# A new order of TensorE's attention work, weight loads issued after the image, and a later GpSimd start in an eight-core kernel

## The chip, the cores and the metric

The program runs on the eight cores of one Trainium2 chip, all with the same code and each with two of the sixteen images (its batch elements 0 and 1). No core talks to another. The time is device microseconds of the slowest core. Inside a core, TensorE (PE; its weight loads are shown as PEld), VectorE (DVE), ScalarE (ACT), GpSimd (POOL) and SyncE (SP, which here only issues DMAs) each run their own list of instructions in order and wait for each other by semaphores.

## The reference

`x` is 16 images of 96 channels and 16 by 16 pixels. Cut to what matters:

```python
x = _L0_conv_ref(x, ...)             # masked conv, then a scan over the 16 rows (an LSTM cell with a
                                     # width-3 conv of the hidden state), a 1x1 skip conv, x + skip
x = x + _L1_conv_ref(_gn(x), Vv, Vh) # group norm; y = Av^T x Ah, A a product of 16 reflections
t = _to_tokens(x)                    # 256 tokens of 96 channels per image
t = t + _L2_attn_ref(_ln_t(t), ...)  # causal attention, 6 heads of 16
t = t + _L2_ffn_ref(_ln_t(t), ...)   # 4 experts of 384, the best two weighted by a softmax gate
t = t + _L3_attn_ref(_ln_t(t), ...)  # causal attention again, other weights
t = t + _L3_ffn_ref(_ln_t(t), ...)   # experts again
```

## The kernel before, in words

**Stages.** A core first runs the 16 rows of the scan, one after the other: per row, gate products on PE (`hidden_gates`, L579), sigmoids on ACT (L384 to L390), cell update on DVE (L1103, L1106), tanh on ACT (L392), the new hidden row on DVE (L1118). PE computes the image's part of four rows ahead (`input_gates`, L561 and L563). Between, DVE builds the reflections' product, whose squares and scaled vectors GpSimd makes (L319 to L325). Then come group norm and the spatial map, and two layers of attention and experts.

**Order.** No scheduler is at work: what each engine does, and when it waits, is written out by hand in one block per engine. In the layers the two images are staggered: batch 1's attention runs into the start of batch 0's experts, and batch 0's next attention begins inside batch 1's experts. Matrix products on fp32 data are split in a rounded and a low part (`xh`, `xl`, `qkv_high`, `qkv_low`, `w1_high`, `w1_low`); DVE and ACT make these parts.

**Attention of a layer `l` and batch `b`.** `transpose_tokens` (L687) puts the normed tokens (`ln_x`) across; ACT or DVE rounds them to `xh` (`round_tokens` L433 on ACT, `round_here` L1179 on DVE); DVE takes the rest (`split_tokens`, L1184); `project_qk` (L699 to L703) and `project_v` (L720 to L722) follow. `scores` (L737 to L746) goes pair of heads by pair, for the row maxima only, which DVE reduces (`reduce_scores`, L1196) and gathers (`make_shift`, L1203). `transpose_shift` (L755) brings the maxima back. `shifted_scores` (L776 to L792) computes the scores again, transposed: products and masks first, then in L792 the product that subtracts the maxima, which needs ACT's copy of them (`copy_shift`, L453). ACT takes the exponentials (L457), `weighted_values` (L801) multiplies by V, ACT copies (`copy_pv`, L462), `transpose_pv` (L811), DVE normalises (L1209, L1213), `transpose_heads` (L817), ACT copies (`copy_heads`, L467), `project_heads` (L823), and DVE adds the result to the tokens (L1220) and norms them.

**Experts.** `start_experts` issues the first `expert_hidden` (L848 to L852), the gate's products and the second `expert_hidden`; then 12 steps of `expert_out` (L867, with a bias product L863 at each expert's start), with a pair of `expert_hidden` ahead of every even step. DVE adds an expert's output after its third step (`add_expert`, L1281). `round_b2` and `split_b2` (L1054, L1059) prepare the biases on DVE.

**Idle products.** `keep_warm(at, n, columns)` (L544) issues `n` products of zeros into a bank that is free; nothing reads them.

**Banks.** PSUM has eight banks, four per batch element; `own_bank(b, k)` is bank `4 b + k`. `shifted_bank` says where a pair's transposed scores go.

**Loads.** SP issues them at the start, without any wait: two parts of `lstm_w` (252 KB each), two of `ws_mid` (48 and 36 KB), then `const` (762 KB), and for each layer `att_w` (432 KB) and `ffn_w` (1544 KB). ACT's queue carries the image (192 KB) and the reflection vectors (34 KB). PE starts on the first row when the image and the masked first part of `lstm_w` (L998) are there; `hidden_gates` of row 1 needs the second part and `ws_mid`. ACT rounds the weights in the rows of the scan, from row 3 on.

## Time and profile before

| | |
|---|---|
| median of 3 runs | 144.61 us (144.47 to 144.77) |
| the profiled execution | 144.98 us |
| its span, slowest core (core 7) | 143.2 us; the other cores 141.7 to 142.4 us |
| busy share of the span | PE 94%, DVE 65%, ACT 56%, POOL 14% |
| granted TensorE clock | 1.00 on all cores |

The span runs from the first to the last instruction of the slowest core; 1.8 us of the execution's time lie outside it. The profile's times count from the span's start.

### The profile page before, as it was taken

How to read it: one execution, taken by the hardware profiler on the slowest of the kernel's cores; microseconds unless marked ns; L12 is line 12 of the kernel's file. 1: busy time of each engine (PE TensorE's matmuls, PEld its weight loads, DVE VectorE, ACT ScalarE, POOL GpSimd, SP SyncE). 2: the span in 40 equal slices, each digit the busy share in tenths (PEclk: the TensorE clock that was granted, in tenths of full speed). 3: DMA queues.
4: the chain of work that ended last, by engine and by line, in shares of the span. 5: the costliest groups of instructions: out<-in, count | busy, mean ns of one | idle time of the engine just before them, and what ended most of it. 6: DMA issues, size and time to landing. Idle time of an engine off the chain costs nothing.

```text
span 143.2 us, 3641 instructions; the slowest of 8 cores (141.7 to 143.2 us)
## 1 busy us (share of the span) xinstructions
PE 134.8 (94%) x1417; PEld 111.5 (78%) x1417; DVE 92.4 (65%) x364; ACT 80.1 (56%) x224; POOL 19.9 (14%) x40
## 2 busy tenths in 40 slices
PE   6899999999898999999989999999999998999992
PEld 5577767776565888677789899989677768999991
DVE  3157767758798697594368967798277444843811
ACT  4034647777692748458454455783762765455442
POOL 7812000000013000001311050000100113014000
PEclk9999999999999999999999999999999999999999
DMA  3999991000000000000000000000000000000001
GB/s 82 182 293 310 305 368 52 7 0 5 0 0 0 2 5 0 0 5 0 0 0 5 0 0 2 5 0 2 0 5 0 0 5 0 0 0 5 0 0 55
DMA packets 1632, 6.08 MB, mean 42 GB/s; under 512 B 224, under 2 KB 656, under 8 KB 1360
## 3 DMA queue, kind: packets, MB, share of 16 engines
q1 hardware_dynamic: 1344, 5.58, 12.7%
q10 hardware_dynamic: 272, 0.28, 0.7%
q8 instruction: 11, 0.18, 0.6%
q14 instruction: 5, 0.04, 0.1%
HBM read 5.66 MB, written 0.20 MB: 41 GB/s over the span
## 4 chain that ended last, share of the span: by engine, by line
PE 71%; DVE 15%; ACT 5%; DMA 4%; issue 2%; POOL 1%; DVEq 0%
PE psum L867 14%; PE psum L544 9%; PE psum L848 5%; PE psum L579 5%; PE psum L801 4%; PE psum L852 4%; PE psum L849 4%; DMA image<-in_x 4%; DVE blk_max L1196 3%; PE psum L699 2%; ACT neg_high L442 2%; PE psum L776 2%; PE psum L561 2%; PE psum L737 2%; PE psum L700 1%
## 5 line engine op out<-in xcount | busy, mean ns | idle before, releaser
L544 PE MATMUL psum<-idle 128*128 128x512 f32 (+1 forms) x91 | 29.5, 442 | 1.2 <-DVE idle L991 1.2
L474 ACT ACTIVATE act_h<-psum,ffn_w 128x256 f32<-128x256 f32 x48 | 20.9, 471 | 16.9 <-PE psum L852 16.6
L867 PE MATMUL psum<-ffn_w,act_h 128*128 128x96 f32 x192 | 26.6, 272 | 0.0
L867 PEld LDWEIGHTS psum<-ffn_w,act_h 128*128 128x128 f32 x192 | 24.3, 191 | 0.1
L544 PEld LDWEIGHTS psum<-idle 128*128 128x128 f32 x91 | 16.9, 205 | 5.8 <-issue 1.8
L848 PE MATMUL psum<-xh,w_high 128*128 128x256 f32 x48 | 15.8, 329 | 0.3
L852 PE MATMUL psum<-xl,w_high 128*128 128x256 f32 x48 | 13.8, 287 | 0.2 <-DVE xl L1184 0.2
L336 POOL TENSOR_TENSOR ln_rstd<-ln_var,half_neg 128x2 f32<-128x2 f32 x8 | 5.6, 699 | 59.5 <-DVE ln_var L1168 59.2
L849 PE MATMUL psum<-xh,w_low 128*128 128x256 f32 x48 | 13.4, 280 | 0.0
L579 PEld LDWEIGHTS psum<-hid,lstm_w 112*48 112x48 f32 x240 | 9.4, 124 | 4.8 <-DVE hid L1118 4.4
L1196 DVE TENSOR_REDUCE blk_max<-psum 128x6 f32<-128x768 f32 x12 | 11.3, 952 | 2.7 <-PE psum L746 2.7
L442 ACT ACTIVATE neg_high<-psum,const 112x256 fp32r<-112x256 f32 x24 | 9.5, 477 | 4.3 <-PE psum L703 4.2
L457 ACT ACTIVATE probs_T<-psum 128x384 f32<-128x384 f32 x24 | 9.9, 497 | 3.3 <-PE psum L792 3.3
L579 PE MATMUL psum<-hid,lstm_w 112*48 112x32 f32 x240 | 11.2, 211 | 0.7 <-issue 0.3
L1281 DVE SCALAR_TENSOR_TENSOR tok<-psum,gate,tok 128x96 f32<-128x96 f32 x28 | 7.6, 313 | 5.1 <-PE psum L867 4.7
L1189 DVE TENSOR_TENSOR qk_split<-psum,neg_high 112x512 fp32r<-112x512 f32 x12 | 8.1, 689 | 4.0 <-ACT neg_high L442 3.8
L848 PEld LDWEIGHTS psum<-xh,w_high 128*128 128x128 f32 x48 | 9.1, 190 | 1.6 <-issue 1.5
L852 PEld LDWEIGHTS psum<-xl,w_high 128*128 128x128 f32 x48 | 9.0, 188 | 0.6 <-DVE xl L1184 0.4
L849 PEld LDWEIGHTS psum<-xh,w_low 128*128 128x128 f32 x48 | 9.1, 190 | 0.0
L342 POOL TENSOR_TENSOR g_exp<-euler,g_diff 128x8 f32<-128x8 f32 x4 | 6.5, 1636 | 18.4 <-DVE g_diff L1244 18.4
L384 ACT ACTIVATE zero_gf<-psum 112x32 f32<-112x32 f32 x16 | 3.2, 200 | 9.6 <-PE psum L579 5.9
L579 PE MATMUL psum<-hid,ws_mid 112*48 112x32 f32 x120 | 7.9, 209 | 0.0
(182 smaller groups left out, 282.5 us busy)
## 6 DMA issues: line engine op xcount, KB each, us to landing
ffn_w<-in_ffn SPq DMA_DIRECT2D x2, 1544.0 KB, 16.8
att_w<-in_att SPq DMA_DIRECT2D x2, 432.0 KB, 12.3
const<-in_const SPq DMA_DIRECT2D x1, 761.5 KB, 8.1
lstm_w<-in_lstm SPq DMA_DIRECT2D x1, 252.4 KB, 6.0
lstm_w<-in_lstm SPq DMA_DIRECT2D x1, 252.0 KB, 4.4
image<-in_x ACTq DMA_DIRECT2D x1, 192.0 KB, 5.4
out<-out_sb SPq DMA_DIRECT2D x1, 96.0 KB, 1.7
ws_mid<-in_lstm SPq DMA_DIRECT2D x1, 48.0 KB, 5.8
```

The costliest lines, as they stand in the source:

```text
L442: last = nc.scalar.activation(neg_high[:, b, j, a, :], own_bank(b, QK[j])[0:GM, a * T:(a + 1) * T], ACT.Copy, scale=neg)
L457: nc.scalar.activation(probs_T[:, b, h, :], shifted_bank(b, h // 2, h % 2)[:, 0:3 * HALF], ACT.Exp, scale=QK_SCALE[l]).then_inc(exp_done[b ...
L474: nc.scalar.activation(act_h[:, b, i % 4, :], hidden_out(b, i), ACT.Gelu, bias=part(ffn_w[l], FFN_AT, "b1")[:, i:i + 1]).then_inc(gelu_don ...
L544: mm(bank[at][:, 0:n], idle[:, 0:HALF], idle[:, 0:n], start=True, stop=True)
L579: last = mm(gate_out(r, q)[:, :, 0, :], taps[tap][:, q, :], hid[:, r, :, tap:tap + W], start=False, stop=tap == 2, skip_group_check=True)
L848: mm(out, w1_high[l][:, w], xh[:, cols], start=True, stop=False)
L849: mm(out, w1_low[l][:, w], xh[:, cols], start=False, stop=False)
L852: mm(out, w1_high[l][:, w], xl[:, cols], start=False, stop=True).then_inc(h_mm[b], 1)
L867: last = mm(out[:, t, :], act_h[:, b, i % 4, t * HALF:(t + 1) * HALF], part(ffn_w[l], FFN_AT, "w2")[:, i * C:(i + 1) * C], start=False, st ...
L1189: tt(qk_split[:, b, j, :, :].rearrange("p a t -> p (a t)"), own_bank(b, QK[j])[0:GM, :], neg_high[:, b, j, :, :].rearrange("p a t -> p (a ...
L1196: nc.vector.tensor_reduce(blk_max[:, b, 2 * j:2 * j + 2, :], pair, AX.X, ALU.max).then_inc(s_max[b], 1)
L1281: last = stt((last_tok if final else tok)[:, at, :], out[:, t, :], gate_scalar[:, at, e, :], tok[:, at, :], ALU.mult, ALU.add)
```

## The change

It moves work and waits; no computation is dropped, and the results are the same sums.

1. **Loads.** The first part of `lstm_w` is loaded for 96 of 112 partitions. SP then waits for the image before it issues the large loads, and `const` comes behind layer 0's two.
2. **GpSimd** waits for the hidden state of row 0 before its reflections.
3. **Attention on PE** gets a new order in both layers: `shifted_scores` is cut in `shifted_products` and `subtract_shift`, so that other work can stand between; for batch 1 the first pair uses batch 0's banks. `weighted_values(l, 1, 1)` moves from behind `start_experts` to ahead of it. `project_v(l + 1, 0)` moves out of batch 1's experts. Idle products are taken out at some places and put in at others (91 of L544 before, 88 of L545 in the listing after).
4. **DVE and ACT** follow: the maxima of layer 1's batch 0 are reduced without an `add_expert` and a weight's low part between; `round_b2` and `split_b2` move; layer 1's tokens of batch 1 are rounded by DVE (`round_here`) and no longer by ACT between two exponentials.

```diff
@@ own banks
         def shifted_bank(b, j, a):
-            return own_bank(0, HIDDEN[a]) if b and j == NJ - 1 else own_bank(b, SCORES[j][a])
+            return own_bank(0 if j == 0 else b, SCORES[j][a])
@@ SP
-            sp.dma_start(lstm_w[:, 0:LSTM_FIRST], lstm_d[:, 0:LSTM_FIRST]).then_inc(lstm_first, 16)
+            sp.dma_start(lstm_w[0:C, 0:LSTM_FIRST], lstm_d[0:C, 0:LSTM_FIRST]).then_inc(lstm_first, 16)
...
-            sp.dma_start(const[:, :], const_d).then_inc(const_loaded, 16)
+            sp.wait_ge(x_loaded, 16)
             for l in range(LAYERS):
                 sp.dma_start(att_w[l][:, :], att_d[l]).then_inc(att_loaded[l], 16)
                 sp.dma_start(ffn_w[l][:, :], ffn_d[l]).then_inc(ffn_loaded[l], 16)
+                if l == 0:
+                    sp.dma_start(const[:, :], const_d).then_inc(const_loaded, 16)
@@ POOL
             pool.wait_ge(vec_loaded, 16)
+            pool.wait_ge(hid_done, 1)
@@ ACT, into layer 1
                     load_table(2 * l + 3, ACT.Exp)
+                    copy_shift(l + 1, 0)
                     copy_v(l + 1, 0)
-                    copy_shift(l + 1, 0)
                     for h in range(NH):
                         exp(l + 1, 0, h)
-                        if h == 3:
-                            round_tokens(2 * l + 2, 1)
@@ PE
             def shifted_scores(l, b, j):
+                shifted_products(l, b, j)
+                subtract_shift(l, b, j)
+
+            def shifted_products(l, b, j):
 
-                pe.wait_ge(s_max[b], NJ * (l + 1))
+                if j == 0 and b:
+                    pe.wait_ge(exp_done[0], NH * (l + 1))
+                else:
+                    pe.wait_ge(s_max[b], NJ * (l + 1))
...
-                if j == 2 and b:
-                    pe.wait_ge(exp_done[0], NH * (l + 1))
-                    pe.wait_ge(pv_copied[0], l + 1)
...
+            def subtract_shift(l, b, j):
                 if j == 0:
                     pe.wait_ge(shiftT_copied[b], l + 1)
@@ PE, layer 0
                     shifted_scores(l, 0, 2)
+                    scores(l, 1, 1)
                     weighted_values(l, 0, 0)
-                    scores(l, 1, 1)
+                    scores(l, 1, 2)
                     weighted_values(l, 0, 1)
-                    scores(l, 1, 2)
+                    project_v(l, 1)
                     transpose_pv(l, 0)
-                    project_v(l, 1)
                     transpose_shift(l, 1)
+                    shifted_products(l, 1, 0)
                     transpose_heads(l, 0)
-                    shifted_scores(l, 1, 0)
+                    subtract_shift(l, 1, 0)
+                    keep_warm(PV, 1, T)
                     project_heads(l, 0)
@@ PE, layer 1
                     scores(l, 1, 2)
+                    keep_warm(PV, 1)
                     project_v(l, 1)
                     transpose_heads(l, 0)
-                    keep_warm(HIDDEN[0], 1)
+                    shifted_products(l, 1, 0)
+                    project_heads(l, 0)
+                    keep_warm(PV, 1, T)
                     transpose_shift(l, 1)
-                    project_heads(l, 0)
-                    shifted_scores(l, 1, 0)
+                    keep_warm(PV, 1)
+                    keep_warm(PV, 1, T)
+                    subtract_shift(l, 1, 0)
@@ PE, both layers
                 weighted_values(l, 1, 0)
-                keep_warm(TOK, (4, 1)[l])
+                keep_warm(TOK, (2, 1)[l])
                 transpose_tokens(2 * l + 1, 0)
-                keep_warm(HEADS, 2)
+                weighted_values(l, 1, 1)
...
                 start_experts(l, 0)
-                weighted_values(l, 1, 1)
@@ PE, into layer 1
-                        if i in (8, 9, 10):
-                            scores(l + 1, 0, i - 8)
-                        if i == 11:
-                            project_v(l + 1, 0)
+                        if i == 8:
+                            scores(l + 1, 0, 0)
...
+                    if i in (8, 9) and l + 1 < LAYERS:
+                        scores(l + 1, 0, i - 7)
                     expert_out(l, 1, i)
                 if l + 1 < LAYERS:
                     transpose_shift(l + 1, 0)
+                    project_v(l + 1, 0)
                     shifted_scores(l + 1, 0, 0)
                     shifted_scores(l + 1, 0, 1)
-                    keep_warm(NBANKS + HIDDEN[1], 2)
+                    keep_warm(NBANKS + HIDDEN[1], 1)
@@ DVE, layer 0 (round_b2(0), round_b2(1), split_b2(0) stood together ahead of add_attention)
+                    round_b2(0)
                     reduce_scores(l, 1, 0)
                     reduce_scores(l, 1, 1)
+                    low_part(0, 1, 2)
                     reduce_scores(l, 1, 2)
                     make_shift(l, 1)
                     normalise_heads(l, 0)
-                    low_part(0, 1, 2)
-                    round_b2(0)
-                    round_b2(1)
-                    split_b2(0)
...
                 norm_stats(first + 1, 0)
+                if l == 0:
+                    split_b2(0)
                 norm_apply(first + 1, 0)
...
                 if l == 0:
+                    round_b2(1)
                     split_b2(1)
@@ DVE, layer 1
                 else:
+                    round_here(first, 1)
                     split_tokens(first, 1)
+                    low_part(1, 1, 3)
@@ DVE, into layer 1
                     reduce_scores(l + 1, 0, 0)
-                add_expert(l, 1, 2)
-                if l + 1 < LAYERS:
                     reduce_scores(l + 1, 0, 1)
-                    low_part(1, 1, 3)
                     reduce_scores(l + 1, 0, 2)
                     make_shift(l + 1, 0)
+                add_expert(l, 1, 2)
                 add_expert(l, 1, 3)
```

Three places on PE show what moves. In layer 0, the end of batch 1's attention, before: L801 are the weighted values, L544 idle products, L687 the transposition of batch 0's tokens, L848 to L852 the first expert's products (gate products follow, then another expert's products).

```order
L801 MATMUL psum<-probs_T,vals 32x256 x3
L801 MATMUL psum<-probs_T,vals 32x128 x3
L544 MATMUL psum<-idle 128x512 x4
L687 MATMUL psum<-const,ln_x 96x128 x2
L544 MATMUL psum<-idle 128x512 x2
L848 MATMUL psum<-xh,w_high 128x256
```

The same place after (the lines are now L809, L545, L688 and L856):

```order
L809 MATMUL psum<-probs_T,vals 32x256 x3
L809 MATMUL psum<-probs_T,vals 32x128 x3
L545 MATMUL psum<-idle 128x512 x2
L688 MATMUL psum<-const,ln_x 96x128 x2
L809 MATMUL psum<-probs_T,vals 32x256 x3
L809 MATMUL psum<-probs_T,vals 32x128 x3
L856 MATMUL psum<-xh,w_high 128x256
```

Two of the four idle products ahead of the transposition are gone, and the second group of weighted values stands where the other two idle products stood.

On PE at the end of batch 1's experts of layer 0, before: L737 to L746 are the last pair's scores, L867 expert outputs, L720 to L722 the products for V, L755 the transposition of the maxima, L776 the transposed scores.

```order
L746 MATMUL psum<-mask_s,mask_t 128x2x64 x4
L867 MATMUL psum<-ffn_w,act_h 128x96 x2
L720 MATMUL psum<-qkv_high,xh 128x96
L721 MATMUL psum<-qkv_low,xh 128x96
L722 MATMUL psum<-qkv_high,xl 128x96
L720 MATMUL psum<-qkv_high,xh 128x96
L721 MATMUL psum<-qkv_low,xh 128x96
L722 MATMUL psum<-qkv_high,xl 128x96
L867 MATMUL psum<-ffn_w,act_h 128x96 x2
L755 MATMUL psum<-const,shift 128x128 x3
L776 MATMUL psum<-qk_split 128x256 x2
```

The same place after (L747, L875, L721 to L723, L756, L781; L871 is an expert's bias):

```order
L747 MATMUL psum<-mask_s,mask_t 128x2x64 x4
L871 MATMUL psum<-b_split,ones_r 128x192
L875 MATMUL psum<-ffn_w,act_h 128x96 x6
L756 MATMUL psum<-const,shift 128x128 x3
L721 MATMUL psum<-qkv_high,xh 128x96
L722 MATMUL psum<-qkv_low,xh 128x96
L723 MATMUL psum<-qkv_high,xl 128x96
L721 MATMUL psum<-qkv_high,xh 128x96
L722 MATMUL psum<-qkv_low,xh 128x96
L723 MATMUL psum<-qkv_high,xl 128x96
L781 MATMUL psum<-qk_split 128x256 x2
```

The last three expert outputs now follow each other, and the products for V stand behind the transposition of the maxima.

On PE in layer 1, where batch 1's maxima come back, before: L817 is the transposition of batch 0's heads, L823 their projection, L785 the masks, L792 the product that subtracts the maxima.

```order
L817 MATMUL psum<-const,heads 96x128 x2
L544 MATMUL psum<-idle 128x512
L755 MATMUL psum<-const,shift 128x128 x3
L823 MATMUL psum<-att_w,heads_T 128x96 x2
L776 MATMUL psum<-qk_split 128x256 x2
L778 MATMUL psum<-qk_split 128x128 x2
L785 MATMUL psum<-mask_t,mask_a 128x2x64 x4
L792 MATMUL psum<-shift_T,neg_sel 128x384 x2
```

The same place after (L825, L781, L783, L790, L831, L545, L756, L800):

```order
L825 MATMUL psum<-const,heads 96x128 x2
L781 MATMUL psum<-qk_split 128x256 x2
L783 MATMUL psum<-qk_split 128x128 x2
L790 MATMUL psum<-mask_t,mask_a 128x2x64 x4
L831 MATMUL psum<-att_w,heads_T 128x96 x2
L545 MATMUL psum<-idle 128x256
L756 MATMUL psum<-const,shift 128x128 x3
L545 MATMUL psum<-idle 128x512
L545 MATMUL psum<-idle 128x256
L800 MATMUL psum<-shift_T,neg_sel 128x384 x2
```

The transposition of the maxima now stands behind the first pair's products and the projection of the heads, and two idle products stand between it and the subtraction.

## Rows read from the trace of the kernel before

**Rows 1.** The cores view, slowest core: span and mean granted TensorE clock.

```profile
core 7: 143.2 us, clock 1.000
```

**Rows 2.** The page's chain of work that ended last, by engine.

```profile
PE 71%; DVE 15%; ACT 5%; DMA 4%; issue 2%; POOL 1%; DVEq 0%
```

**Rows 3.** Core 7's timeline, start: start us, us, engine, line, instruction, [wait <-releaser].

```profile
5.15 0.35 DVE L998 TENSOR_TENSOR lstm_w<-lstm_w 96x192 f32<-96x192 f32 x1 [3.02 <-DMA lstm_w<-in_lstm]
6.25 0.37 PE L561 MATMUL psum<-image,lstm_w 96*48 96x32 f32 x4 [0.43 <-DMA image<-in_x]
7.13 0.60 DVE L1103 TENSOR_TENSOR i_kept<-zero_gf,i_cell 48x32 f32<-48x32 f32 x1 [1.63 <-ACT zero_gf L384]
8.81 0.25 PE L579 MATMUL psum<-hid,lstm_w 112*48 112x32 f32 x4
```

**Rows 4.** The same timeline of PE on core 3.

```profile
5.49 0.28 PE L561 MATMUL psum<-image,lstm_w 96*48 96x32 f32 x4
7.79 0.28 PE L579 MATMUL psum<-hid,lstm_w 112*48 112x32 f32 x4
```

**Rows 5.** The same timeline of PE on core 0.

```profile
8.57 0.28 PE L579 MATMUL psum<-hid,lstm_w 112*48 112x32 f32 x4 [0.39 <-DMA ws_mid<-in_lstm]
```

**Rows 6.** The page's GB/s in 40 slices, and its DMA issues (us to landing).

```profile
GB/s 82 182 293 310 305 368 52 7 0 5 0 0 0 2 5 0 0 5 0 0 0 5 0 0 2 5 0 2 0 5 0 0 5 0 0 0 5 0 0 55
...
image<-in_x ACTq DMA_DIRECT2D x1, 192.0 KB, 5.4
```

**Rows 7.** Core 7's timeline of ACT, layer 1's first expert weight is rounded.

```profile
29.91 0.63 ACT L378 ACTIVATE w_high<-ffn_w 128x512 fp32r<-128x512 f32 x1
```

**Rows 8.** Core 7's timeline, layer 0, end of the attention: ACT, DVE, PE.

```profile
62.87 0.38 ACT L467 ACTIVATE heads_T<-psum 96x256 f32<-96x256 f32 x1
...
66.41 0.57 DVE L1173 TENSOR_SCALAR ln_x<-tok,ln_mv,ln_rstd 128x96 f32<-128x96 f32 x2 [0.81 <-POOL ln_rstd L336]
...
63.58 0.69 PE L823 MATMUL psum<-att_w,heads_T 97*128 97x96 f32 x4
...
66.45 1.20 PE L544 MATMUL psum<-idle 128*128 128x512 f32 x4
67.49 0.38 PE L687 MATMUL psum<-const,ln_x 128*96 128x128 f32 x2
...
68.48 0.35 PE L848 MATMUL psum<-xh,w_high 128*128 128x256 f32 x1
...
69.96 0.85 PE L801 MATMUL psum<-probs_T,vals 128*32 128x256 f32 x12
70.74 0.39 PE L848 MATMUL psum<-xh,w_high 128*128 128x256 f32 x1
```

**Rows 9.** Core 7's timeline, layer 0's experts: DVE's bias rounding, PE's products on `xl`.

```profile
62.87 0.61 DVE L1054 CAST b_high<-ffn_w 2x384 fp32r<-2x384 f32 x2
...
82.16 0.38 PE L852 MATMUL psum<-xl,w_high 128*128 128x256 f32 x1 [0.24 <-DVE xl L1184]
```

**Rows 10.** Core 7's timeline of PE, from layer 0's experts into layer 1.

```profile
97.06 0.29 PE L720 MATMUL psum<-qkv_high,xh 128*128 128x96 f32 x1
...
97.75 0.65 PE L867 MATMUL psum<-ffn_w,act_h 128*128 128x96 f32 x4
...
101.42 0.42 PE L687 MATMUL psum<-const,ln_x 128*96 128x128 f32 x2 [0.27 <-DVE ln_x L1173]
```

**Rows 11.** Core 7's timeline, layer 1's attention: PE, then ACT's exponentials.

```profile
110.52 0.55 PE L755 MATMUL psum<-const,shift 128*128 128x128 f32 x3 [0.25 <-DVE shift L1204]
110.90 0.58 PE L823 MATMUL psum<-att_w,heads_T 97*128 97x96 f32 x4
...
111.92 0.39 PE L792 MATMUL psum<-shift_T,neg_sel 64*128 64x384 f32 x2
...
118.01 0.39 PE L848 MATMUL psum<-xh,w_high 128*128 128x256 f32 x1
...
112.34 2.41 ACT L457 ACTIVATE probs_T<-psum 128x384 f32<-128x384 f32 x6 [0.75 <-PE psum L792]
```

More of the change, by code:

```diff
@@ L787, in shifted_scores @@
                            skip_group_check=True)
+            def subtract_shift(l, b, j):
                 if j == 0:
                     pe.wait_ge(shiftT_copied[b], l + 1)
+                out = [shifted_bank(b, j, a) for a in range(2)]
                 for a in range(2):
@@ L1056, in split_b2 @@
             def split_b2(l):
-                dve.wait_ge(b2_rounded, LAYERS)
+                dve.wait_ge(b2_rounded, l + 1)
                 stt(b2_split[0:2, l, :, :].rearrange("p e d -> p (e d)"), b2_high[:, l, :].bitcast(F32),
```

## The prediction

> **What bounds the kernel now.** I read the cores first: the slowest spans 143.2 us at a granted TensorE clock of 1.00 [rows 1], so the clock is at its upper level, 2.4 GHz, everywhere. Then the chain that ended last: 71% of it is PE and 15% DVE [rows 2]. PE is the engine to count on, and a removed wait of another engine is worth only what PE had to stand still, or fill with idle products, for it. So I walked PE's timeline through the four stretches that the change touches, noting for each moved group what ended last ahead of it. The idle products matter in this walk: a gap filled by them looks like work, but the hole is there all the same, and an idle product that outlasts its hole is itself the delay.
>
> **The start.** On core 7 PE takes up the scan at 6.25, after a wait of 0.43 for the image; the masked weights were ready at 5.15 + 0.35 = 5.50, so nothing else held it [rows 3]. On core 3 the same product starts at 5.49 [rows 4]. Row 1's first `hidden_gates` follows after 2.56 on core 7 (6.25 to 8.81) and 2.30 on core 3 (5.49 to 7.79) [rows 3, 4]. On core 0 it stands at 8.57 and waits 0.39 for `ws_mid` [rows 5]. These cores run the same code, so their starts differ by landings alone. With the large loads out of the way the image can be earlier by at most 0.75 (6.25 to 5.50), and row 1 by at most 8.81 − 7.79 = 1.02. At the least nothing is gained. The lower end has something for it: in the first two slices of 143.2 / 40 = 3.58 us the core moves 82 and 182 GB/s [rows 6], that is 0.29 + 0.65 = 0.94 MB by 7.2, little more than the 0.83 MB of the small loads and the image that were issued ahead. So hardly a tenth of a megabyte of `const` can have stood in the image's way on this core. Against it, the other cores' large loads run at the same time, and cores whose small loads were done went on to large ones. I take the middle, **−0.5**.
>
> The Trainium skill ("DMA: Bandwidth & Descriptors", section "Queues, rings and completion order") says that SP and ACT each own a ring on the same DMA engines, that an engine takes turns between the rings, and that a ring's descriptors are taken in order. By that rule the large loads, last in SP's ring, are behind SP's own small loads, and the image in ACT's ring has its turn either way: the start term would be 0 instead of −0.5. The bytes just counted agree with it; the spread of starts between cores is open under it.
>
> The large loads themselves: issued after the image, they come at most 6.1 − 2.7 = 3.4 us later (0.7, the image's issue, plus 5.4 is 6.1 [rows 6]; the first one, `const`, is now issued at about 2.7). They now fade out in the seventh slice, 21.5 to 25.1 [rows 6], so the last bytes come by 28.5 at the latest. Layer 1's expert weights are first read at 29.91 [rows 7]. Cost nothing, hidden by the scan; the cover ends where the loads come 29.9 − 25.1 = 4.8 us later.
>
> GpSimd's wait costs nothing I can find: DVE's first L1103 takes 0.60 beside GpSimd's squares, after waiting 1.63 for ACT [rows 3]; a shorter one is worth 0 to 0.4, and it lies beside PE's own queue of 2.3 to 2.56 us of input products. Its new place is row 1, where DVE waits in the same way. I count 0; it is inside the start's bounds.
>
> **Layer 0's attention.** `project_heads` runs at 63.58, although ACT's copy ended at 62.87 + 0.38 = 63.25: PE was inside the first transposed scores. In the new order only the subtraction and a half-length idle product stand ahead; it can start at about 63.35, −0.23. DVE and GpSimd then norm the tokens; `ln_x` ended at 66.41 + 0.57 = 66.98, now 66.75. But PE transposes them only at 67.49, because four idle products hold it from 66.45, (67.49 − 66.45) / 4 = 0.26 each. With two of them PE is free at about 66.85, just after `ln_x`: −0.64. From the transposition to the first `expert_hidden` are 0.99 (67.49 to 68.48), the time for DVE's rounding. In this hole the second `weighted_values`, 70.74 − 69.96 = 0.78, now replaces two idle products (all [rows 8]). The hole is long enough; being a little tight, it may cost 0.05 to 0.1. So the first `expert_hidden` is −0.58, and what stood behind `start_experts` needs 0.78 less: together **−1.4** at the place of 70.74. Bounds: −1.5, and −0.8 if the exponentials aren't there when the second group wants them.
>
> **Layer 0's experts.** `round_b2(1)`, 0.61 / 2 = 0.30 of DVE, now stands ahead of `split_tokens` of batch 1, and there PE already waits 0.24 for `xl` [rows 9]. I count **+0.2** (bounds 0, if other DVE work has moved away ahead of it, and +0.3).
>
> **Into layer 1.** `project_v`, 97.75 − 97.06 = 0.69, no longer stands ahead of the last `expert_out`. Its outputs release DVE's last `add_expert`, then the norm, then the transposition at 101.42, which waits 0.27 for `ln_x` [rows 10]: that chain is shorter by 0.69. On PE `project_v` now lies where it waited for ACT's copy of the maxima, and one idle product of 0.26 falls out, so PE is ready for the earlier transposition. `xh` is made by DVE at once and not by ACT between exponentials; that takes at most 0.1 more off, since a pair's scores fill this time on PE anyway. **−0.75** (bounds −0.9, and −0.3 if DVE, which also gets the rounding and a weight's low part, is late).
>
> **Layer 1's attention.** Here the order costs something. `transpose_shift` ran at 110.52 after a wait of 0.25 for the maxima. Now it is behind the products of the first pair and `project_heads`, 111.92 − 110.90 = 1.02 together, and a half idle product, 0.13; the other idle product only changed sides. That gives 110.27 + 1.02 + 0.13 = 111.4, or +0.9. Behind it the copy and the subtraction follow at once, where before PE had the products still to do, so the exponentials start not at 112.34 but near 113.05: +0.7. The transposition of the tokens behind the weighted values, and with it the first `expert_hidden`, are late by the same 0.7 to 0.8. Then the 0.78 of the second `weighted_values` is again saved, ahead of the second pair at 118.01 [rows 8, 11]. **−0.05**, bounds −0.8 (PE bound throughout, the late transposition hidden) and +0.3.
>
> **The sum.** −0.5 − 1.4 + 0.2 − 0.75 − 0.05 = −2.5. Everything after 118 is PE's expert work and keeps the shift. The profiled execution took 144.98, so 142.5 for one like it; the median of the runs is 144.61, 0.37 lower. Part of that 0.37 is a start like core 7's here, so I count the start against the median as −0.4: 144.61 − 2.4 = **142.2**.
>
> **Rivals.**
> *The loads' new place gives the start nothing* (bytes and ring order above): row 1 stays where it was, the attentions' 2.0 are left, 142.6 to 142.7. For it: the count of bytes. Against: starts from 5.49 to 6.25 on one program [rows 3, 4].
> *The later exponentials of layer 1 are not paid back*, and DVE's larger share in the experts costs 0.3 more: the second `weighted_values` then waits on them in the hole, its 0.78 is lost, and the layer is +0.7: 142.2 + 0.75 + 0.3 = 143.2. For it: ACT's six exponentials are 2.41 in a row [rows 11], and PE has only two more transposed scores to do behind them.
> *The start and layer 1 both give their upper bounds*: 142.2 − 0.6 − 0.5 = 141.1.
> *Slower: the clock.* With three idle products fewer in all, PE shows real holes, above all of 1 us behind the tokens' transposition. If the clock fell to its lower level, 1.2 GHz, every product of the following stretch would take twice as long; a loss decides against the change once 2.4 us of products run at half rate. One such stretch from 68.5 to 72 would cost 3.5 and give 145.7. Against it: the hole is filled with real products, PE's waits that I found are 0.24 to 0.43 [rows 3, 9, 10], and with those the mean clock is 1.00 [rows 1].
> *No change*: each saved hole reappears behind PE's next wait for DVE, which has 15% of the chain [rows 2]; 144.6.
>
> **How the numbers follow.** As summed, 141.7 to 142.7: 0.55. A start without gain, 0.2, ends at that case's upper edge, so half of it is in the 0.55; its other half and layer 1 not paid back, 142.7 to 143.6: 0.1 + 0.13 = 0.23. More gained, below 141.7: 0.12. No change: 0.04. Slower: 0.06. The likeliest case's own range is 141.7 to 142.7. The range for 8 in 10 reaches from 141.3 to 143.3. A measurement of this kernel tells about 0.2% from no change; by these cases faster 0.90, within 0.2% 0.04, slower 0.06.
>
> **What would show it.** In the changed profile: PE's first input products near 5.5 to 5.8 on all cores and row 1 before 8.3; large loads landing by 28.5 with no wait of ACT for them; in layer 0 the tokens' transposition at most 0.2 behind `ln_x`, followed by weighted values without a wait for exponentials; a wait for `xl` of some 0.4 in the experts; the step from the last `expert_out` to the transposition into layer 1 shorter by 0.7; layer 1's exponentials later by 0.7 against their neighbours, but the second expert pair not. It is wrong if PE waits for exponentials ahead of the moved weighted values, if the start stands at the same time on the slowest core, or if a row shows a clock under 1.00.

## The result and the profile after

| | before | after |
|---|---|---|
| median | 144.54 us | 142.72 us |
| ratio | | 0.9869 (95% interval 0.983 to 0.9908) |
| the profiled execution | 144.98 us | 142.47 us |
| its span, slowest core | 143.2 us | 140.7 us |

The ratio is a gain of 1.9 us on 144.54, between 1.3 and 2.5; that is 142.65. Forecast were 142.2 us and 141.3 to 143.3. The medians take in every execution, while the ratios leave out single slow ones: one of the changed kernel's four (149.64, two cores at a granted clock of 0.92; the other three have a median of 142.47), one of e9's four (164.2), one of e11's six (150.1) and one of e12's six (155.5). In the profiled execution the slowest core is now core 6; the cores view and the page's chain of work:

```profile
core 6: 140.7 us, clock 0.997
```

```profile
PE 72%; DVE 16%; ACT 6%; issue 2%; POOL 2%; DVEq 0%
```

PE is the bound as before. The 0.997 is the time after PE's last product: in the windows view the stretch from 138 us on has a granted clock of 0.84, all those before it have 1.00.

**The start**, PE on core 6 and then on core 2 (start us, us, engine, line, instruction):

```profile
5.75 0.38 PE L562 MATMUL psum<-image,lstm_w 96*48 96x32 f32 x4
...
8.40 0.25 PE L580 MATMUL psum<-hid,lstm_w 112*48 112x32 f32 x4
```

```profile
5.54 0.28 PE L562 MATMUL psum<-image,lstm_w 96*48 96x32 f32 x4
...
7.80 0.25 PE L580 MATMUL psum<-hid,lstm_w 112*48 112x32 f32 x4
```

No wait for the image is left (0.43 on core 7 before, [rows 3]). Yet row 1 of the slowest core comes at 8.40, late by the same kind of spread as before: on core 6 four small products take 0.38, on core 2 0.28. Behind row 1 there is a second spread: from hidden row 5 to 6 core 7 before takes 2.31, and six cores of this profile 2.01 to 2.69 (core 6 2.18), where the other cores of both take 1.91. In the profile of e1 (below), with the same loads, no core is that long there, and what lengthens the row is open.

**The layers** are best read from the last hidden row on, since the time up to it differs between executions and, from that row, all eight cores of a kernel agree within 0.1 us at every place below. The row itself, in the kernel before on core 7, with GpSimd's power of layer 0 (for a comparison further on):

```profile
38.16 0.19 DVE L1118 TENSOR_TENSOR hid<-out_gate,cell_tanh 48x32 f32<-48x32 f32 x1
...
65.68 0.70 POOL L336 TENSOR_TENSOR ln_rstd<-ln_var,half_neg 128x2 f32<-128x2 f32 x1 [20.03 <-DVE ln_var L1168]
```

The changed kernel on core 6, layer 0: the same two, ACT's copy of the heads, DVE, then PE.

```profile
37.62 0.19 DVE L1132 TENSOR_TENSOR hid<-out_gate,cell_tanh 48x32 f32<-48x32 f32 x1
...
64.84 0.99 POOL L339 TENSOR_TENSOR ln_rstd<-ln_var,half_neg 128x2 f32<-128x2 f32 x1 [19.73 <-DVE ln_var L1182]
...
62.31 0.38 ACT L470 ACTIVATE heads_T<-psum 96x256 f32<-96x256 f32 x1 [0.46 <-PE psum L825]
...
64.67 0.60 DVE L1073 SCALAR_TENSOR_TENSOR b_split<-b_high,const,ffn_w 2x384 fp32r<-2x384 f32 x1
65.87 0.57 DVE L1187 TENSOR_SCALAR ln_x<-tok,ln_mv,ln_rstd 128x96 f32<-128x96 f32 x2 [0.60 <-POOL ln_rstd L339]
...
62.80 0.63 PE L831 MATMUL psum<-att_w,heads_T 97*128 97x96 f32 x4
...
65.62 0.73 PE L545 MATMUL psum<-idle 128*128 128x512 f32 x2
66.49 0.42 PE L688 MATMUL psum<-const,ln_x 128*96 128x128 f32 x2
66.84 0.85 PE L809 MATMUL psum<-probs_T,vals 128*32 128x256 f32 x12
67.63 0.39 PE L856 MATMUL psum<-xh,w_high 128*128 128x256 f32 x1
...
68.91 0.37 PE L856 MATMUL psum<-xh,w_high 128*128 128x256 f32 x1
```

The moved weighted values (66.84) stand right behind the tokens' transposition, without a wait for exponentials. Batch 1's low part in layer 0's experts, and the transposition into layer 1, on PE:

```profile
80.52 0.39 PE L860 MATMUL psum<-xl,w_high 128*128 128x256 f32 x1 [0.44 <-DVE xl L1198]
...
99.21 0.42 PE L688 MATMUL psum<-const,ln_x 128*96 128x128 f32 x2 [0.26 <-ACT probs_T L460]
```

Layer 1, ACT's exponentials and then PE:

```profile
110.80 2.41 ACT L460 ACTIVATE probs_T<-psum 128x384 f32<-128x384 f32 x6 [0.53 <-PE psum L800]
...
109.25 0.49 PE L756 MATMUL psum<-const,shift 128*128 128x128 f32 x3
...
113.23 0.38 PE L688 MATMUL psum<-const,ln_x 128*96 128x128 f32 x2
...
115.60 0.36 PE L856 MATMUL psum<-xh,w_high 128*128 128x256 f32 x1
```

The table takes each place's start less that of the last hidden row, on the slowest core of each kernel's profile (38.16 before, 37.62 after; e9, e6 and e12 are experiments below). The second pair is the first pair of `expert_hidden` behind `start_experts`, at 70.74 before and 68.91 after in layer 0.

| us after the last hidden row | before | e9 | after | e6 | e12 |
|---|---|---|---|---|---|
| layer 0: heads' projection | 25.4 | 25.4 | 25.2 | 25.1 | 25.2 |
| tokens' transposition | 29.3 | 29.3 | 28.9 | 28.9 | 28.6 |
| second pair of expert products | 32.6 | 31.7 | 31.3 | 31.3 | 31.1 |
| transposition into layer 1 | 63.3 | 62.4 | 61.6 | 61.5 | 61.1 |
| layer 1: batch 1's exponentials | 74.2 | 73.3 | 73.2 | 72.3 | 71.9 |
| tokens' transposition | 76.6 | 75.7 | 75.6 | 74.4 | 74.0 |
| second pair of expert products | 79.9 | 78.1 | 78.0 | 76.8 | 76.8 |
| the end | 105.0 | 103.2 | 103.1 | 102.0 | 101.9 |

So the layers gave 1.95 us, and the slowest core's last hidden row is 0.5 earlier in this pair of profiles (38.16 to 37.62): 0.4 of it up to row 1, 0.1 in the scan. What of that is the change's, the first three experiments say.

### The profile page after: what moved, and what is told of

It is laid out like the page before. It is cut to its first block, busy times and chain, and to the rows that moved or that the text cites. A ratio compares the mean times of both kernels' runs of the same rounds, so it can differ in the third digit from the quotient of the medians.

```text
span 140.7 us, 3634 instructions; the slowest of 8 cores (139.7 to 140.7 us)
## 1 busy us (share of the span) xinstructions
PE 133.1 (95%) x1414; PEld 111.0 (79%) x1414; DVE 92.3 (66%) x365; ACT 79.8 (57%) x223; POOL 20.2 (14%) x40
## 4 chain that ended last, share of the span: by engine, by line
PE 72%; DVE 16%; ACT 6%; issue 2%; POOL 2%; DVEq 0%
PE psum L545 13%; PE psum L875 12%; PE psum L580 5%; PE psum L856 4%; PE psum L809 4%; PE psum L860 4%; PE psum L857 3%; PE psum L700 2%; ACT probs_T L460 2%; POOL ln_rstd L339 2%; ACT neg_high L445 2%; PE psum L800 2%; PE psum L562 2%; PE psum L701 2%; PE psum L704 2%
## 5 line engine op out<-in xcount | busy, mean ns | idle before, releaser
L545 PE MATMUL psum<-idle 128*128 128x512 f32 (+1 forms) x88 | 28.9, 442 | 1.2 <-DVE idle L1005 1.2
L875 PE MATMUL psum<-ffn_w,act_h 128*128 128x96 f32 x192 | 26.3, 272 | 0.0
L875 PEld LDWEIGHTS psum<-ffn_w,act_h 128*128 128x128 f32 x192 | 24.2, 191 | 0.1
L545 PEld LDWEIGHTS psum<-idle 128*128 128x128 f32 x88 | 16.6, 207 | 5.9 <-issue 2.0
L856 PE MATMUL psum<-xh,w_high 128*128 128x256 f32 x48 | 15.8, 329 | 0.0
L856 PEld LDWEIGHTS psum<-xh,w_high 128*128 128x128 f32 x48 | 9.1, 190 | 0.5 <-issue 0.4
## 6 DMA issues: line engine op xcount, KB each, us to landing
ffn_w<-in_ffn SPq DMA_DIRECT2D x2, 1544.0 KB, 15.7
```

What stands on the lines that cost most here:

```text
L545: mm(bank[at][:, 0:n], idle[:, 0:HALF], idle[:, 0:n], start=True, stop=True)
L856: mm(out, w1_high[l][:, w], xh[:, cols], start=True, stop=False)
L875: last = mm(out[:, t, :], act_h[:, b, i % 4, t * HALF:(t + 1) * HALF], part(ffn_w[l], FFN_AT, "w2")[:, i * C:(i + 1) * C], start=False, st ...
```

## The experiments

Each ratio is to the kernel before, run beside it; 0.9869 is the changed kernel's.

**e1, the loads' new place alone**

```diff
-            sp.dma_start(const[:, :], const_d).then_inc(const_loaded, 16)
+            sp.wait_ge(x_loaded, 16)
```

(and the two other lines of the change on SP)

> The kernel before with the loads' new place alone (first weights in 96 partitions, large loads issued when the image is there). Theory: the image lands earlier, PE's first input product at 5.5 to 5.75 on every core, and the median falls by 0.3 us; but the large loads now share the queues with the instruction fetches of the scan, so the interval between hidden rows 5 and 6, 1.9 us, grows to 2.1 or more on several cores and takes back 0.2 to 0.3 of a start gain of 0.5. Rival 1, ring order: the image is not earlier at all; 0.0, or +0.2 with the lengthened row. Rival 2: the whole start term of the prediction and no lengthened row: -0.5.

Measured: 0.9984 (0.9951 to 1.0016), 144.27 us beside 144.30. No gain that can be told from nothing, though this interval by itself would still hold a gain of 0.5. The lengthened row was not there either: in that execution one core of eight has two rows longer, by 0.06 and 0.11, and no other; so that half of the theory fell. Why the start gains nothing is seen on core 3, one of the two slowest (142.5): the masked weights on DVE,

```profile
4.37 0.35 DVE L1000 TENSOR_TENSOR lstm_w<-lstm_w 96x192 f32<-96x192 f32 x1 [2.24 <-DMA lstm_w<-in_lstm]
```

the image's way from issue (at 0.74) to landing,

```profile
DMA to landing us min/median/max: 4.0/4.0/4.0
```

and PE:

```profile
3.06 2.76 PE L546 MATMUL psum<-idle 128*128 128x512 f32 x6
5.75 0.38 PE L563 MATMUL psum<-image,lstm_w 96*48 96x32 f32 x4
...
6.54 1.32 PE L546 MATMUL psum<-idle 128*128 128x512 f32 x3
...
8.68 0.25 PE L581 MATMUL psum<-hid,lstm_w 112*48 112x32 f32 x4
```

Both inputs were there by 4.75, and PE began at 5.75, because its own idle products took until then, 0.45 each ((5.75 − 3.06) / 6), where one takes 0.26 in layer 0 [rows 8], and this although the granted clock reads 1.00 there. The first products behind them were slow too. The image's landing is not what holds the slowest core.

The image itself does land earlier, so the ring-order rival is right about the time and wrong about the image. Over all cores its way from issue to landing takes 3.5 to 5.4 (4.5 on average) in the four profiles with the old loads (before, e2, e3 and e9), and 3.4 to 4.6 (4.05 on average) in the ten with the new ones. PE's idle products cover that 0.4.

**e2, GpSimd's later start alone** (`pool.wait_ge(hid_done, 1)` and nothing else)

> The kernel before with GpSimd's later start alone. Theory: nothing, 0.0 within 0.15 us, since the long first product of DVE (0.60 us) was seen on one core of eight and lay beside PE's own queue. Rival: it was part of the late row 1 of the slowest core, then the median falls by up to 0.4 us.

Measured: 0.9985 (0.9954 to 1.0017), 144.36 us. Nothing, as expected.

**e3, the attentions alone** (the loads and GpSimd as before)

> The changed kernel with the loads and GpSimd as before, so the new order of the attentions alone. Theory: the time from the last hidden row to the end falls by 1.95 us on every core, as in the changed kernel (105.0 to 103.05), the start is the old one, and the median is 1.9 to 2.0 us under the kernel before (ratio 0.9865). Then the start's share of the whole change is close to nothing. Rival: the start carries 0.5 us of the gain, then this one is only 1.4 us faster.

Measured: 0.9843 (0.9792 to 0.9893), 142.43 us, with 103.1 us from the last hidden row to the end. On its slowest core that row comes at 37.55, with the old loads, no later than the changed kernel's 37.62. So the new order on PE, DVE and ACT is the whole gain as far as these runs can tell; loads and GpSimd add nothing to it that shows.

**e9, one move of the new order alone, on the kernel before**

```diff
                 transpose_tokens(2 * l + 1, 0)
-                keep_warm(HEADS, 2)
+                weighted_values(l, 1, 1)
...
                 start_experts(l, 0)
-                weighted_values(l, 1, 1)
```

> The kernel before with one move alone: the second weighted values of batch 1 stand ahead of the experts, in place of two idle products, in both layers. Theory: this move makes most of the gain. In layer 0 the second pair of expert products comes 0.6 to 0.8 us earlier against the last hidden row (32.55), in layer 1 again 0.6 to 0.8 (79.83 becomes 78.4); the median falls by 1.2 to 1.5 us, so about 70% of the attention's 1.95. Rival: the gain needs the rest of the new order, since the exponentials are not there yet in the old one; then PE waits for ACT ahead of the moved values and the median falls by less than 0.6 us.

Measured: 0.9863 (0.9834 to 0.9893), 142.55 us: as much as the whole change, and more than expected. PE on core 3 (last hidden row at 37.51):

```profile
66.84 0.38 PE L687 MATMUL psum<-const,ln_x 128*96 128x128 f32 x2
67.15 0.85 PE L801 MATMUL psum<-probs_T,vals 128*32 128x256 f32 x12
67.93 0.38 PE L848 MATMUL psum<-xh,w_high 128*128 128x256 f32 x1
...
69.20 0.38 PE L848 MATMUL psum<-xh,w_high 128*128 128x256 f32 x1
```

From the transposition to the first expert product it is 1.09 instead of 0.99, and the 0.78 behind is gone; it saves 0.9 per layer (0.68 by these two, the rest in shorter gaps between the products behind), 1.8 of the 1.95. The table shows what the rest does: 0.4 more in layer 0, another 0.4 up to layer 1 (62.4 to 61.6), and in layer 1 it is given back: from that transposition to the second pair e9 takes 15.7, the changed kernel 16.4.

**e4, no idle products in the attentions** (every `keep_warm` at `PV`, `TOK` and `HIDDEN[1]` taken out of the changed kernel)

> The changed kernel without the nine idle products of the two attentions (those on PE between the layers' real products); the start's stay. Theory: they only fill holes whose end other engines set, and the granted clock stays at 1.00 without them: the time of the changed kernel, 0 to 0.3 us less. Rival, the clock: without them TensorE's clock falls to its lower level behind a hole, the products of the following stretch take twice as long, and the kernel is more than 1.5 us slower than the changed one.

Measured: 0.9786 (0.9734 to 0.9839), 141.71 us, 102.4 from the last hidden row to the end. More than expected, all of it in layer 1: exponentials 0.4 earlier, the tokens' transposition 0.7. In layer 0 and ahead of layer 1 nothing moves. The clock did not fall here in any of the six executions (0.996 or more on every core), though there are holes (see e11).

**e6, and the maxima first in layer 1** (on e4)

```diff
-                    project_heads(l, 0)
                     transpose_shift(l, 1)
+                    project_heads(l, 0)
                     subtract_shift(l, 1, 0)
```

> The kernel without the attentions' idle products, and in layer 1 the transposition of the maxima ahead of the heads' projection instead of behind it. Theory: the order of the change costs its exponentials in layer 1: they start 0.5 us earlier than without this edit (72.74 after the last hidden row becomes 72.2), the projection is 0.4 us later, and of this 0.3 us reach the end (102.4 becomes 102.1). Rival: the tokens' norm behind the projection ends last, then the exponentials are earlier and the end is the same or 0.1 to 0.4 later.

Measured: 0.9776 (0.9746 to 0.9806), 141.19 us. Exponentials 0.46 earlier than in e4, the end 0.4 (102.4 to 102.0): the theory, with a little more of it reaching the end. On PE, core 7 (last hidden row at 37.40):

```profile
108.08 0.55 PE L756 MATMUL psum<-const,shift 128*128 128x128 f32 x3
108.46 0.58 PE L831 MATMUL psum<-att_w,heads_T 97*128 97x96 f32 x4
109.21 0.44 PE L800 MATMUL psum<-shift_T,neg_sel 64*128 64x384 f32 x2 [0.16 <-ACT shift_T L456]
```

ACT's copy now runs beside the projection, and the subtraction waits 0.16 for it.

**e5, the bias product out of the norm**

```diff
                 norm_stats(first + 1, 0)
-                if l == 0:
-                    split_b2(0)
                 norm_apply(first + 1, 0)
                 round_here(first + 1, 0)
                 split_tokens(first + 1, 0)
+                if l == 0:
+                    split_b2(0)
```

(PE's wait for it moves behind `start_experts`)

> The changed kernel, but DVE's 0.60 us bias product stands behind the low part of the tokens and no longer beside GpSimd's power in layer 0's norm. In the changed kernel the normed tokens came no earlier against the last hidden row than before (28.25 in both), though the heads' projection came 0.25 earlier. Theory: the two engines hinder each other, and the power took 0.3 us more beside the bias product; apart, the normed tokens are 0.3 us earlier, the tokens' transposition 0.2 to 0.3, and the median 0.2 us lower than that of the changed kernel. Rival: DVE's own queue made it late (the bias product ends after the power), then the same 0.3. Rival 2: PE's idle products and the weighted values hold the transposition anyway: 0.0.

Measured: 0.9845 (0.9803 to 0.9886), 142.06 us. The intervals of this and of the changed kernel overlap; the places don't: on all cores the tokens' transposition stands at 28.6 instead of 28.9, the end at 102.9. GpSimd on core 5:

```profile
64.55 0.70 POOL L339 TENSOR_TENSOR ln_rstd<-ln_var,half_neg 128x2 f32<-128x2 f32 x1 [19.72 <-DVE ln_var L1181]
```

Its power takes 0.70 again, as before, and not the 0.99 that it took while DVE's bias product ran from 64.67 to 65.27. DVE's own queue was not the cause (that product ended 0.6 ahead of `ln_x`).

**e7, layer 1's biases in layer 1** (`round_b2(1)` and `split_b2(1)` behind layer 1's `norm_apply`)

> The changed kernel, but layer 1's bias parts (0.34 and 0.60 us of DVE) are made in layer 1, in DVE's idle time behind the normed tokens, and no longer ahead of the low part of batch 1's tokens in layer 0. Theory: PE's wait of 0.44 us for that low part goes, and everything behind it comes 0.4 us earlier; the median falls by 0.4 us against the changed kernel. Rival: the wait only moves to the next DVE result (the gate or the added expert), less than 0.15 us stays.

Measured: 0.9849 (0.9812 to 0.9885), 142.09 us; by the places 0.2 earlier from the experts on, half of what was expected. PE, core 0:

```profile
80.18 0.39 PE L860 MATMUL psum<-xl,w_high 128*128 128x256 f32 x1 [0.24 <-DVE xl L1198]
```

0.24 of the wait stays, as before the change [rows 9]: that part is not DVE's biases. What it is stays open.

**e8, one instead of three idle products in the start** (`keep_warm(7, 1)`)

> The changed kernel with one instead of three idle products between the first row's input products and those of the next rows. Theory: PE's queue, and not the hidden state of row 0, holds row 1 (2.3 us from the first input product to row 1's first product on every core whose products take 0.28 us). Without two idle products of 0.25 to 0.43 us that step is 1.8 to 1.9, and the median is 0.3 to 0.5 us under the changed kernel's. Rival: the hidden state (7.1 to 7.5 plus its own 0.2 us) or the second weights end last; at most 0.1 us.

Measured: 0.9814 (0.9772 to 0.9857), 141.91 us. The interval overlaps the changed kernel's, but the places differ: row 1 comes at 7.2 to 7.9 over the eight cores, in the changed kernel at 7.4 to 8.4. PE's queue held it.

**e10, six instead of nine idle products ahead of the image** (`keep_warm(7, 6)`)

> The changed kernel with six instead of nine idle products ahead of the image's first input product. Theory: not the image's landing but PE's own rate sets the slowest core's start: on the cores where the idle products take 0.43 us each they end at 5.75, a good half us after the image and the masked weights are there, and what follows them is slow too. With three fewer, the first input product starts at 5.0 to 5.4 on those cores, as the landings allow, and row 1 follows 0.3 to 0.5 us earlier, if the rate rises as early as before. Rival 1: the rate then rises as much later, and row 1 of the slowest core stays at 8.4 to 8.7 or is later: the median is that of the changed kernel or 0.1 to 0.5 above it. Rival 2, the landings: the first input product stays at 5.75.

Measured: 161.67 us, no ratio; three of its four executions took 161.6 to 161.8, the other 156.7. In each of the four two or three cores of eight span 154.6 to 160.0, the others 138.9 to 141.6. The first rival holds, far beyond its numbers. The cores view of one execution:

```profile
core 3: 139.0 us, clock 1.000
...
core 5: 159.8 us, clock 1.000
```

PE on core 3, then on core 5:

```profile
4.75 0.28 PE L562 MATMUL psum<-image,lstm_w 96*48 96x32 f32 x4 [0.38 <-DVE lstm_w L1012]
...
7.00 0.25 PE L580 MATMUL psum<-hid,lstm_w 112*48 112x32 f32 x4
```

```profile
4.88 0.38 PE L562 MATMUL psum<-image,lstm_w 96*48 96x32 f32 x4 [0.34 <-DVE lstm_w L1012]
...
7.25 0.67 PE L562 MATMUL psum<-image,lstm_w 96*48 96x128 f32 x4
...
8.93 0.34 PE L580 MATMUL psum<-hid,lstm_w 112*48 112x32 f32 x4
```

On both, PE now begins when the weights are there, as the theory had it. On core 5 it then stays slow through the whole scan. The granted clock reads 1.00 there all the same, so the level is not shown by that row; the products' own durations are stretched (0.67 for the group at 7.25, which takes 0.43 on core 3), and so they are in e11's rows at 0.50.

**e11, e4, e5, e6 and e7 together**

> The three edits of the layers together: no idle products in the attentions, the maxima's transposition ahead of the projection in layer 1, and the two bias products of DVE moved. Theory: each takes what it took alone, since they lie at different places: from the last hidden row to the end 105.0 (before), 103.05 (changed), 102.0 (idle and order), less 0.16 and 0.18, so 101.65; the median 3.3 us under the kernel before, ratio 0.977. Rival: the bias product's place behind the low part of the tokens collides with the gate when no idle product stands there, and one of the 0.17 is lost: 101.8 to 102.0.

Measured: 0.9822 (0.9771 to 0.9873), 142.50 us, and neither account: on five cores the end stands at 101.9 to 102.0, on three at 103.4. Core 2, windows (us, busy of PE, PEld, DVE, ACT, POOL with counts, granted clock, DMA share, GB/s):

```profile
96.00:98.00 2.00, 1.70 (x23) 1.39 (x22) 1.09 (x7) 1.40 (x5) 0.70 (x1) 1.00 0.02 4
98.00:99.00 1.00, 0.62 (x6) 0.44 (x8) 0.48 (x3) 0.74 (x2) 0.00 (x0) 0.99 0.00 0
99.00:100.00 1.00, 1.00 (x10) 0.69 (x8) 0.97 (x3) 0.00 (x0) 0.00 (x0) 0.50 0.00 0
100.00:101.00 1.00, 1.00 (x6) 0.98 (x5) 0.46 (x3) 0.87 (x2) 0.00 (x0) 0.50 0.00 0
101.00:102.00 1.00, 1.00 (x6) 1.00 (x6) 0.00 (x0) 0.26 (x1) 0.00 (x0) 0.50 0.00 0
102.00:103.00 1.00, 1.00 (x9) 1.00 (x8) 0.39 (x1) 0.74 (x3) 0.00 (x0) 0.80 0.00 0
```

and PE there:

```profile
98.38 0.43 PE L688 MATMUL psum<-const,ln_x 128*96 128x128 f32 x2 [0.68 <-ACT probs_T L460]
...
99.46 0.63 PE L800 MATMUL psum<-shift_T,neg_sel 64*128 64x384 f32 x2
```

Behind a wait of 0.68, where the changed kernel has an idle product and 0.26, the granted clock falls from 1.00 to 0.50, 1.2 GHz, for some 3.4 us (a 0.80 over the last window is 0.4 of it at 0.50), and these cores lose 1.5 us: the tokens' transposition in layer 1 stands at 75.5 instead of 74.0. Of the other four executions in the ratio two have one such core each (0.985 and 0.986) and two none. The wait alone does not decide it: the same 0.67 to 0.69 stands on the other five cores here, and on all eight cores of e4's and e6's profiles, without a fall. What else it takes stays open.

**e12, what paid, with that idle product back** (e5, e7, e8; in layer 1 no idle products and e6's order)

> The changed kernel with the edits that paid: one instead of three idle products in the start, the two bias products of DVE moved, and in layer 1 no idle products and the maxima's transposition ahead of the projection; layer 0's two idle products with the short one, and the one between the layers, stay. Theory: with the idle product back in the 0.68 us wait between the layers the clock does not fall there, so each edit keeps what it took: from the last hidden row to the end 101.7, a start 0.4 earlier than the changed kernel's, the granted clock at 0.996 or more on all cores, and a median of 140.4 to 140.8, ratio 0.973. Rival: the fall did not hang on that hole but on the shorter way there, then cores with 0.985 are seen again and the median is 141.5 to 142.5.

Measured: 0.9755 (0.9734 to 0.9776), 140.84 us, the fastest here. PE on core 2:

```profile
97.25 0.50 PE L545 MATMUL psum<-idle 128*128 128x512 f32 x1
97.99 0.43 PE L688 MATMUL psum<-const,ln_x 128*96 128x128 f32 x2 [0.25 <-ACT probs_T L460]
```

and DVE in layer 1:

```profile
111.11 0.60 DVE L1068 SCALAR_TENSOR_TENSOR b_split<-b_high,const,ffn_w 2x384 fp32r<-2x384 f32 x1
111.65 0.41 DVE L1188 CAST xh<-psum 96x256 fp32r<-96x256 f32 x1
```

All cores read 0.996 or more, and the end stands at 101.9 on each, 0.2 short of the sum of the single gains: from layer 1's tokens' transposition to the second pair it takes 2.8 where e6 takes 2.4, since the biases that e7 put there now hold the rounding of the tokens up to 111.65. By these rows some 0.2 to 0.4 is still open to a better place for them, an estimate. The clock stays up in this profile with the idle product back at the place of e11's wait, which fits that wait as a part of the cause. Whether the shorter start makes executions like e10's likelier isn't shown.

## Why the prediction came out as it did

**The start, −0.5 (−0.4 against the median): failed.** e1 and e2 moved nothing that can be told from noise, and e3 has the whole gain without them. The step at fault is the reading that starts differ by landings alone, so that an earlier image makes an earlier row 1. The image did land earlier, by 0.4 on average (e1). On core 7 before it was late (0.43 of wait); but the slowest core of most profiles has PE at 5.75 behind slow idle products, with the image there, and e8 shows that this queue is what holds row 1. So the first rival has the time right, but its count of bytes does not keep the image in place: even a tenth of a megabyte takes 0.3 to 0.6 us at the 182 to 293 GB/s of [rows 6], an estimate. From the turns that, by the Trainium skill ("DMA: Bandwidth & Descriptors", section "Queues, rings and completion order"), a DMA engine takes between its rings, the prediction drew a start term of 0. The time of e1 (0.9984) agrees with that 0, but not for that reason, as the image did land earlier.

**Loads and GpSimd cost nothing: held.** ACT reads layer 1's expert weights at 29.4 on core 6 without a wait for a DMA; e2 shows GpSimd's part.

**Layer 0, −1.4: −1.3.** The projection came 0.24 earlier (0.23 forecast). The normed tokens did not: 65.87 − 37.62 and 66.41 − 38.16 are both 28.25. The prediction costed `split_b2` at nothing, without naming its new place inside the norm; there it lengthens GpSimd's power by 0.29 (e5). The Trainium skill ("SBUF — State Buffer", section "SBUF: two separate sides") says that GpSimd and a VectorE instruction with two SBUF inputs lock each other out of a shared pair of ports for a whole instruction. The bias product is of that kind, and 0.99 against 0.70 agrees in kind; a block of the whole time that the two share (64.84 to 65.27) would be 0.43, and 0.29 was measured. The tokens' transposition came 0.46 earlier and not 0.64, and the hole is lengthened by 0.15 and not 0.05 to 0.1. That the move gains a good 0.78 was right, and the largest part of all (e9).

**Layer 0's experts, +0.2: +0.2**, the wait is 0.44 instead of 0.24, and e7 takes it back.

**Into layer 1, −0.75: −0.6.** That is from PE's wait for `xl` to the transposition. PE's last expert output ends 0.63 earlier (0.69 forecast), and from there to the transposition it is 3.08 instead of 3.02: both added experts now stand behind the maxima on DVE (the prediction counted one). The sign that the prediction named, a step from the last `expert_out` to the transposition shorter by 0.7, did not come; `project_v` stood ahead of that output, and its time is saved there. The row at 99.21 names the exponentials, but the program lets the transposition wait for `ln_x` alone, which ends at 99.15.

**Layer 1, −0.05: −0.2.** The exponentials are later by 0.65 against the transposition into layer 1 (+0.7 forecast), and the saved 0.9 is more than the 0.78 counted. That 0.7 came out has some luck in it: by e4 the idle products make 0.4 of the lateness, for which the prediction counted 0.13, and by e6 the order makes 0.46. The idle products cost the tokens' transposition behind another 0.3.

**The sum.** Layers −2.0 forecast, −1.95 measured; start −0.4 forecast, about 0 measured. 142.2 was too low by the start. That the layers came within 0.05 is partly luck: layer 0 and the way into layer 1 gave some 0.1 and 0.15 less than forecast, layer 1 some 0.2 more.

**The rivals.** That the loads give nothing is what happened: its 142.6 to 142.7 stands beside the 142.65 of the ratio, and it explains the distance to 142.2. Of the second rival the late exponentials are seen (0.65), yet no wait stands ahead of the moved values, and they are paid back. The clock fell in no layer of the changed kernel's profile; but e11 shows that it can fall behind a single wait of 0.68. The price put on one such stretch, 3.5, was twice too high there: the fall lasted 3.4 us, half of that is 1.7, and 1.5 was measured.

## What to carry to other kernels

Read a hole from the wait behind it, not from what fills it: real work that is ready (0.78 of weighted values) was worth its whole length (0.9 per layer in e9) in place of idle products, and one such move was worth as much as the entire reordering. Idle products are a price as well as a guard: take each out singly, and look at the granted clock of every core over several executions before keeping the change. Move small work of one engine only after looking at what runs beside it on the others, and time from a mark behind the noisy start, where cores agree within 0.1 us.

## What the runs showed of the hardware

Behind a wait of PE of 0.68 the granted clock fell from 1.00 to 0.50 on three cores of eight in e11, and behind 0.25 with one idle product ahead on none (e12); the same 0.68 passed without a fall on e11's other cores and in e4 and e6. The Trainium skill ("TensorE: Matmul & The Clock Gate", Part 1) has these two levels and lets activity decide between them; the rows agree in that the falls came behind a wait. With three idle products fewer ahead of the scan, three of eight cores spanned 154.6 to 159.8 us and the others 139.0 to 141.6, while the granted clock read 1.00 (e10): where that row and the durations of equal products differ, look at the durations. GpSimd's power of two columns takes 0.70 alone and 0.99 beside a DVE product (e5). And the image, on another queue, landed 0.4 us earlier on average once the large loads were held back and the first one was 36 KB smaller (4.5 to 4.05), which was worth nothing that shows while PE's own queue ended later (e1).
